# Moving small attention-tail operations between VectorE and GpSimd, and reordering TensorE's work around them

### What does this kernel compute?

```python
# layer 0: graph attention; adj is 1024x1024, x is 8x1024x128
h = x @ others_weight
e = u1[:, idx1] + u2[:, idx2]                 # leaky ReLU follows
att = softmax(where(adj > 0, e, NEG_BIG), axis=1)
x = layernorm(x + einsum('bik,bkl->bil', att, h) + x @ self_weight)
# layer 1: gated graph network, 5 steps, in_matrix = out_matrix = adj
m = adj @ h                                   # twice
z = sigmoid([m, m] @ w3.T + b3 + h @ u3.T + bu3)
r = sigmoid([m, m] @ w4.T + b4 + h @ u3.T + bu3)
hv = tanh([m, m] @ w5.T + b5 + (r * h) @ u5.T + bu5)
h = (1 - z) * h + z * hv
x = layernorm(x + h)
```

### What was edited?

The extras of tiles 5 to 7 are computed on VectorE, as those of tiles 0 to 4 were. The last tile's `hs` is computed on VectorE, straight from the PSUM bank. On GpSimd the last tile's `weight` comes ahead of its `g_hi`. TensorE takes `upper_rows` of tile 5 after `lower_rows` of tile 7, with those of tiles 6 and 7. In the first norm VectorE makes the low part of the first half's last two tiles before it aggregates the statistics of the second half's last two; TensorE takes two groups of low products earlier.

```diff
@@ gpsimd
 def shared_weight(t):
+    pool.wait_ge(rtotal_ready, t + 1)
     pool.tensor_scalar(weight[:, t:t + 1], ...)
-def extras(t):
-    c = slice(t, t + 1)
-    pool.wait_ge(c_absent_ready, t + 1)
-    pool.tensor_scalar(extra[:, c], c_absent[:, c], H / ABSENT, deg[:, c], ALU.mult, ALU.add)
 for t in range(NT):
-    if t + 1 >= LATE and t + 1 < NT:
-        extras(t + 1)
-    scale_h(t)
+    if t < NT - 1:
+        scale_h(t)
     if t + AHEAD < NT:
         mark_absent(t + AHEAD)
+    if t == NT - 1:
+        shared_weight(t)
     weigh_high(t)
-    shared_weight(t)
+    if t < NT - 1:
+        shared_weight(t)
@@ vector
+def scale_last_h():
+    t = NT - 1
+    dve.wait_ge(rtotal_ready, NT)
+    dve.tensor_scalar(hs[:, t, :], bH[t // HT][:, t % HT * D:t % HT * D + D], rtotal[:, t:t + 1], None,
+                      ALU.mult).then_inc(last_hs_ready, 1)
...
-        if t + 1 < LATE:
+        if t + 1 < NT:
             extras(t + 1)
+        if t == NT:
+            scale_last_h()
         if two:
             weigh_low(t - 2)
...
             first_statistics(1, 1)
-            first_aggregate(1, 1)
         dve.wait_ge(x1_ready[u], QT)
         dve.wait_ge(first_hN_hi_ready[u], QT)
         first_low(u, 1)
+        if u == 0:
+            first_aggregate(1, 1)
@@ tensor
 for t in range(NT):
-    if 1 <= t < NT - 1:
+    if 1 <= t < NT - 2:
         upper_rows(t - 1)
     lower_rows(t)
     if t > 0:
         without_neighbours(t - 1)
 without_neighbours(NT - 1)
-upper_rows(NT - 2)
-upper_rows(NT - 1)
+for t in range(NT - 3, NT):
+    upper_rows(t)
...
 first_low(0, 0, 0)
+first_low(0, 0, 1)
 first_low(0, 1, 0)
 pe.wait_ge(low_copied[1], 16 * HT)
 first_high(1, 0, 0)
 first_high(1, 1, 0)
-first_low(0, 0, 1)
+first_low(0, 1, 1)
 first_high(1, 2, 0)
 first_high(1, 3, 0)
-first_low(0, 1, 1)
```

More of the change, by code:

```diff
@@ L27 @@
 AHEAD = 3
-LATE = 5
 PITCH = N + 16
@@ L143, in build_program @@
         extra_ready = sem("extra_ready")
-        late_extra_ready = sem("late_extra_ready")
         total_ready = sem("total_ready")
@@ L148, in build_program @@
         hs_ready = sem("hs_ready")
+        last_hs_ready = sem("last_hs_ready")
         g_hi_ready = sem("g_hi_ready")
@@ L207, in build_program, with hs_done @@
         stored = sem("stored")
+        def hs_done(t):
+            return (hs_ready, t + 1) if t < NT - 1 else (last_hs_ready, 1)
         def tiles(u):
@@ L347, in weigh_high @@
                 def weigh_high(t):
-                    pool.wait_ge(hs_ready, t + 1)
+                    pool.wait_ge(*hs_done(t))
                     pool.wait_ge(prob_ready, t + 1)
@@ L354, in shared_weight @@
                 def shared_weight(t):
+                    pool.wait_ge(rtotal_ready, t + 1)
                     pool.tensor_scalar(weight[:, t:t + 1], prob[:, t, H:H + 1], rtotal[:, t:t + 1], 1.0, ALU.mult, ALU.mult)\
                         .then_inc(weight_ready, 1)
-                def extras(t):
-                    c = slice(t, t + 1)
-                    pool.wait_ge(c_absent_ready, t + 1)
-                    pool.tensor_scalar(extra[:, c], c_absent[:, c], H / ABSENT, deg[:, c], ALU.mult, ALU.add)\
-                        .then_inc(late_extra_ready, 1)
                 for t in range(AHEAD):
@@ L639, in totals @@
                     dve.wait_ge(prob_ready, t + 1)
-                    dve.wait_ge(*((extra_ready, t + 1) if t < LATE else (late_extra_ready, t - LATE + 1)))
+                    dve.wait_ge(extra_ready, t + 1)
                     dve.tensor_scalar(total[:, c], prob[:, t, H:H + 1], extra[:, c], psum_[:, c], ALU.mult, ALU.add)\
@@ L938, in lower_rows @@
                 def lower_rows(t):
-                    pe.wait_ge(hs_ready, t + 1)
+                    pe.wait_ge(*hs_done(t))
                     for q in range(HT):
```

### What did one profiled run look like?

One profiled execution on the slowest core, in us unless ns is written; L12 is line 12 of the kernel. 1 busy time (PEld: TensorE's weight loads), 2 busy tenths in 40 slices (PEclk: granted clock), 3 DMA queues, 4 the chain that ended last, 5 costly groups with the idle time before them and its releaser, 6 DMA issues.

```text
span 117.3 us, 1738 instructions; the slowest of 8 cores (116.3 to 117.3 us)
## 1 busy us (share of the span) xinstructions
PE 108.8 (93%) x546; PEld 86.5 (74%) x546; DVE 69.8 (59%) x221; ACT 66.1 (56%) x143; POOL 53.8 (46%) x89
## 2 busy tenths in 40 slices
PE   6999999799999999999999999999999999999900
PEld 6988869587847887887777877778877788785700
DVE  1104989567993379722888426786157962347970
ACT  4018999572765887424767227683247832464970
POOL 3014689689544640970316910439304099536000
PEclk9999999999999999999999999999999999999995
DMA  3899999960000000000000000000000000000005
GB/s 73 185 316 330 327 311 390 398 241 11 0 3 6 0 0 0 0 0 0 0 3 0 6 0 0 0 0 0 0 0 0 6 0 0 0 0 0 0 0 179
DMA packets 3608, 8.16 MB, mean 70 GB/s; under 512 B 528, under 2 KB 1168, under 8 KB 3600
## 3 DMA queue, kind: packets, MB, share of 16 engines
q1 hardware_dynamic: 3456, 8.00, 21.0%
q10 hardware_dynamic: 144, 0.07, 0.2%
HBM read 5.44 MB, written 0.52 MB: 51 GB/s over the span
## 4 chain that ended last, share of the span: by engine, by line
PE 64%; DMA 10%; DVE 7%; POOL 4%; ACT 4%; SPq 4%; issue 3%; POOLq 0%; DVEq 0%
PE bank L987 30%; DMA adj_in<-adj_turned 10%; PE bank L1000 6%; PE bank L996 6%; PE bank L997 6%; PE bank L1057 4%; SPq L268 3%; PE bank L1008 2%; PE bank L1006 2%; PE bank L1015 2%; PE bank L1045 2%; PE bank L1041 2%; PE bank L1040 2%; ACT adj_in L568 2%; PE bank L1050 1%
## 5 line engine op out<-in xcount | busy, mean ns | idle before, releaser
L987 PE MATMUL bank<-adjT,hN_hi 128*128 128x512 f32 x80 | 24.1, 400 | 0.2 <-DVE hN_hi L704 0.2
L987 PE MATMUL bank<-adjT,hN_lo 128*128 128x512 f32 x80 | 23.2, 401 | 0.3 <-DVE hN_lo L709 0.3
L392 POOL TENSOR_TENSOR adj_in<-adj_in,hT 128x512 f32<-128x512 f32 x6 | 7.7, 1289 | 27.2 <-ACT adj_in L522 27.2
L987 PEld LDWEIGHTS bank<-adjT,hN_hi 128*128 128x128 f32 x80 | 14.8, 188 | 4.3 <-issue 0.9
L987 PEld LDWEIGHTS bank<-adjT,hN_lo 128*128 128x128 f32 x80 | 14.5, 188 | 3.8 <-DVE hN_lo L709 0.9
L750 DVE TENSOR_TENSOR m_lo<-bank,m_hi 128x512 fp32r<-128x512 f32 x10 | 6.9, 688 | 11.8 <-ACT m_hi L508 11.8
L508 ACT ACTIVATE m_hi<-bank 128x512 fp32r<-128x512 f32 x10 | 6.0, 600 | 13.1 <-PE bank L987 13.1
L996 PE MATMUL bank<-m_hi,gate_hi 128*128 128x512 f32 x29 | 12.6, 435 | 0.0
L1000 PE MATMUL bank<-m_lo,gate_hi 128*128 128x512 f32 x29 | 11.6, 399 | 0.0
L997 PE MATMUL bank<-m_hi,gate_lo 128*128 128x512 f32 x29 | 11.5, 395 | 0.0
L387 POOL TENSOR_TENSOR hT_lo<-hT,hT_hi 128x512 fp32r<-128x512 f32 x8 | 10.3, 1288 | 0.7
(11 more groups left out here) (142 smaller groups left out, 228.7 us busy)
## 6 DMA issues: line engine op xcount, KB each, us to landing
adj_in<-adj_turned SPq DMA_DIRECT2D x8, 512.0 KB, 10.3
adjT<-adj_in SPq DMA_DIRECT2D x8, 256.0 KB, 8.8
xT<-x_turned SPq DMA_DIRECT2D x1, 512.0 KB, 5.2
gate_in<-gate_w SPq DMA_DIRECT2D x1, 512.0 KB, 8.7
out<-adj_in SPq DMA_DIRECT2D x1, 256.0 KB, 2.5
head_in<-head SPq DMA_DIRECT2D x1, 128.0 KB, 5.0
out<-adj_in SPq DMA_DIRECT2D x1, 128.0 KB, 1.9
head_in<-head SPq DMA_DIRECT2D x1, 65.0 KB, 1.8
```

Source lines behind the costliest of these rows:

```text
L392: pool.tensor_tensor(rest[u], rest[u], before(n)[u][:], ALU.mult).then_inc(rest_ready[u], 1)
L987: i = pe.matmul(bM[o][:], part[k][:, q, :], adjT[:, k * HT + q, cols(o)], start=(first and part is parts[0] and q == 0), stop=(last and pa ...
```

### How long did it take before?

| what | before |
|---|---|
| three timed runs, median | 120.24 us (119.56 to 121.22) |
| the profiled execution's own time | 119.13 us |
| span in the profile, slowest core | 117.3 us |
| granted TensorE clock, mean of that core | 0.990 |
| TensorE busy | 108.8 us, 93% |
| VectorE, ScalarE, GpSimd busy | 69.8, 66.1, 53.8 us |
| extra on GpSimd, L362 x3 | 0.26 us each, 20.3 to 24.6 us |
| extra on VectorE, L634 x5 | 0.20 us each, 10.0 to 17.0 us |
| last adjacency tile arrives (ScalarE and GpSimd start on it) | 21.7 us |

### What was expected?

A ladder of small operations on VectorE, GpSimd and ScalarE was taken to bound the stretch, with TensorE waiting. 0.65 - 0.1 + 0.05 gave about 0.6 us (0.5%) less: 119.5 us, between 118.6 and 120.5.

### What happened to the run time?

The edit saved 1.3% of the run time.

The changed kernel took 118.71 us (median, 118.36 to 119.18). The ratio to the kernel before is 0.9874, with a 95% interval of 0.9825 to 0.9923. That is 1.5 us less (0.0126 x 120), and by the interval 0.9 to 2.1 us. The forecast was about 0.6 us less, 119.5 us, with a range of 118.6 to 120.5: the time lies just inside the range, and the gain is more than twice the forecast one. A few executions of these kernels had one core 2 to 3 us longer than the others (in one of 120.62 us, core 3 at 118.8 us with a granted clock of 0.978); every ratio here leaves them out, the medians do not.

The account below looks back on a forecast made before the run.

Parts of the forecast that it names:

- the extras as free: VectorE's three extras, 3 x 0.20 us, fall where it waits for adjacency or weight: cost nothing, at most 0.1 us.
- The last h on VectorE: Behind the last reciprocal: hs 0.45 us sooner, weight's 0.27 us off the way to g_lo; statistics some 0.65 us sooner.
- The deferred upper rows: On TensorE: add about 0.5 us behind last lower rows, themselves 0.5 us sooner; first product from 29.36 to about 28.8.
- The order of the low parts: In the first norm: removes the 0.28 us wait at 33.09, but VectorE's ladder keeps its work: 0 to 0.1 us.
- all behind the norm only shifts: After the norm: everything moves earlier by what the norm gained, about 0.6 us.

### Why was the prediction right about the direction and short by half?

The forecast was 119.5 us, about 0.6 us less than before, between 118.6 and 120.5 us. The kernel took 118.71 us, 1.5 us less by the ratio. That this lies inside the range is due to the width of the range, which came from the scatter of the runs; the sum behind the forecast was less than half of the gain.

**The main cause.** Moving three one-column operations, the extras of tiles 5 to 7 (each enters its tile's softmax total), from GpSimd to VectorE gave 0.82 us of the 1.32 us by which the stretch from the last adjacency tile to the first rounding of m shrank (15.79 to 14.97 us with that alone; 14.47 us with everything). Alone it took the kernel to 119.12 us, ratio 0.9915 (0.9868 to 0.9961), 1.0 us less. Half of the 0.82 us, 0.43 us, comes before the last logits: the first of the extras on GpSimd put off the `weight` on which VectorE waited 0.47 us, with the last logits behind it in VectorE's queue. Another 0.28 us comes behind the last reciprocal, where GpSimd reached the last tile's h sooner (0.33 us after the reciprocal began, 0.72 us before the change), and 0.12 us in the norm.

**The step that failed: the extras as free.** The prediction said that they cost VectorE nothing, or at most 0.1 us. As far as that goes it was right, but it asked only what they add where they go, not what they had cost where they were, and so it put at nothing a term that measured 0.82 us. The traced core hid it as well. The slowest core, from which the rows came, was the only one of the eight on which ScalarE waited long for the last tile. The kernel before, timeline of core 0:

```profile
20.55 0.74 DVE L620 CUSTOM_DVE_ANT_0 nlogit<-bank,absent,nlogit 128x512 f32<-128x512 f32 x1
...
21.72 0.63 ACT L439 ACTIVATE adjT<-adj_in 128x513 fp32r<-128x513 f32 x1 [1.09 <-DMA adj_in<-adj_turned]
...
23.35 0.74 DVE L620 CUSTOM_DVE_ANT_0 nlogit<-bank,absent,nlogit 128x512 f32<-128x512 f32 x1
```

There the last logits came 2.80 us after those before them and the transfer bounded them, so GpSimd's delay was covered. On the seven others they came 2.00 us after, bounded by GpSimd. The tail, from the last adjacency tile to the first rounding of m, measured 15.35 us on core 0 and 15.78 to 15.84 us on the others.

**The last h on VectorE: right size, wrong owner.** The forecast was that the statistics start 0.65 us sooner after the last reciprocal, because h is made on VectorE and the weight ahead of `g_hi`. They start 0.59 us sooner (2.17 to 1.58 us). But with the extras moved alone they already started at 1.89 us, and adding the last h and its weight left 1.90 us, since they then waited 0.46 us for TensorE. Only with the upper rows of tile 5 out of the way did 1.58 us come. The last h and the upper rows are worth 0.32 us together, and the last h with its weight nothing at this point without them. That the total came near 0.65 us is luck: 0.28 of the 0.59 us came from the extras, which the forecast did not count there, and the rest needed the upper rows, which it had as a cost.

**The deferred upper rows: not a cost.** TensorE's products of tile 5's upper rows, put behind the last lower rows, were booked as a loss of up to 0.1 us. They do hold the norm's first product back, by 0.19 us (2.09 us after the statistics, 1.90 us without them), as the prediction feared, but TensorE has room behind it. The prediction had the last upper rows of the kernel before end at 28.96 us, where their row gives 29.12 us (28.72 + 0.40), and let the first product come 0.56 us sooner (29.36 to 28.8 us); from the last reciprocal it came 0.39 us sooner (4.06 to 3.67 us). The deferred upper rows clear the way for the last lower rows, and their net worth is 0.20 us (14.67 to 14.47 us).

**The order of the low parts: a little more than said.** Forecast was 0 to 0.1 us. VectorE's order gives 0.13 us: from the second half's statistics to the last low part it takes 4.33 us for 4.46 us (both with the upper rows in their old place). TensorE's order gives none: with it put back alone the stretch stayed at 14.47 us and the kernel took 118.59 us. The gap of 0.28 us that it was to close was not on the way to the end: in the kernel with the extras and the last h moved, but both engines' old order of the low parts, it was already down to 0.01 us (core 1), and that length stayed at 4.46 us.

**What no step had: VectorE held up by GpSimd.** The first low part of the norm on VectorE overlaps a subtraction on GpSimd. How long it takes depends on when GpSimd ends. Core 1, timelines of the kernel before, of the kernel with the extras alone moved, of the change, and of the change with both reorderings undone (TensorE's upper rows and the norm's low parts), in this order:

```profile
29.70 1.01 POOL L333 TENSOR_TENSOR gate_lo<-gate_sum,gate_hi 128x384 fp32r<-128x384 f32 x1
30.28 0.72 DVE L709 TENSOR_TENSOR hN_lo<-x,hN_hi 128x256 fp32r<-128x256 f32 x1
```

```profile
29.01 1.01 POOL L333 TENSOR_TENSOR gate_lo<-gate_sum,gate_hi 128x384 fp32r<-128x384 f32 x1
29.71 0.59 DVE L709 TENSOR_TENSOR hN_lo<-x,hN_hi 128x256 fp32r<-128x256 f32 x1
```

```profile
29.52 1.00 POOL L335 TENSOR_TENSOR gate_lo<-gate_sum,gate_hi 128x384 fp32r<-128x384 f32 x1
30.27 0.55 DVE L716 TENSOR_TENSOR hN_lo<-x,hN_hi 128x256 fp32r<-128x256 f32 x1
```

```profile
29.02 1.02 POOL L335 TENSOR_TENSOR gate_lo<-gate_sum,gate_hi 128x384 fp32r<-128x384 f32 x1
30.08 0.43 DVE L716 TENSOR_TENSOR hN_lo<-x,hN_hi 128x256 fp32r<-128x256 f32 x1
```

Where the two overlap, VectorE ends 0.28 to 0.30 us after GpSimd ends, whenever it began (31.00 - 30.71, 30.30 - 30.02, 30.82 - 30.52); without overlap it takes 0.43 us. The same holds on all eight cores of each of these four profiles. A shorter queue on GpSimd thus paid a second time: the length from the first statistics to the second half's went from 3.84 to 3.72 us with the extras moved, and to 3.54 us with the last h moved too. The upper rows give 0.13 us of it back (3.68 us), since the statistics come sooner and meet GpSimd again. This reading rests on when the instructions ran in these traces; no run took GpSimd's subtraction away.

**The sum.** The extras give 0.82 us, the last h with its weight 0.17, VectorE's order 0.13 and the upper rows 0.20: 1.32 us in the tail, where the timed gain is 0.9 to 2.1 us. Each share is the step from one kernel to the next in this order, read from one profile of each; timed, every one of these kernels is faster than the one before, but their times (119.12 us with the extras alone, then 118.41, 118.98 and 118.59 us, and 118.71 us for the change) overlap too far to rank them. The prediction's 0.6 us holds the part behind the reciprocal at about its size and misses the 0.43 us ahead of it and about 0.3 us in the norm. That all behind the norm only shifts was right: 80.2 us on core 1 both times.

### What carries over to other kernels?

When work moves between engines, price its old place as carefully as its new one: follow who waits for the engine that is relieved, and what stands behind that waiter in its own queue. Before trusting a wait in the slowest core's trace, read the same stretch on the other cores; a late transfer on one can cover the wait that bounds the rest. Lengths inside a core, from one landmark to another, told changes of 0.1 us apart where the timed medians could not.

### What did the runs show of the hardware?

- A VectorE subtraction of 128x256 with both inputs in SBUF took 0.43 us alone and, on core 1, 0.55 to 0.72 us beside a GpSimd subtraction that had begun first, ending 0.28 to 0.30 us after it. The Trainium skill, "SBUF — State Buffer", section "Who interferes with whom", says that a VectorE instruction with two SBUF inputs contends with a GpSimd instruction that reads SBUF, and that whoever comes later is blocked fully, not slowed. The traces agree in that the end follows GpSimd's end and not the length of the overlap by some rate. They differ a little from a full block: after GpSimd's end only 0.28 to 0.30 of the 0.43 us were left, so the first 0.13 us or so ran beside it.
- The extra, a one-column operation (128x1), took 0.26 us on GpSimd and 0.20 us on VectorE. Its cost in the queue is not that difference: on GpSimd the instruction behind the extra began 0.35 us after it (20.70 to 21.05 us), while on VectorE it fitted into a round that stayed at 1.57 us.
- The time at which ScalarE took up the last adjacency tile differed by more than a microsecond between cores of one execution (20.37 to 21.72 us before, 20.70 to 22.28 us after), which is as much as the whole gain. It arose from waits for transfers, for the last tile itself on core 0 before the change (1.09 us) and elsewhere mostly for earlier ones: ahead of the third tile's pass ScalarE idled 0 to 0.53 us before and 0 to 0.99 us after the change.
